# Both layers as one-level Strassen products, layer 0 for pairs of samples, layer 1 per sample

### What is the reference?

```python
# x (8, 512, 2048) f32; base weight (2048, 2048); LoRA rank 16; 8 layer-1 weights (2048, 2048)
def _L0_cond_ref(x, adapter_ids, base_weight, base_bias, lora_A_w, lora_B_w):
    result = jnp.einsum('bsd,od->bso', x, base_weight) + base_bias
    A = lora_A_w[adapter_ids]
    Bw = lora_B_w[adapter_ids]
    h = jnp.einsum('bsd,brd->bsr', x, A)
    return (result + jnp.einsum('bsr,bor->bso', h, Bw)).astype(x.dtype)

def _L1_cond_ref(x, weight, adapter_ids):
    return jnp.einsum('bsi,boi->bso', x, weight[adapter_ids])

x = x + _L0_cond_ref(x, itok_B_6_15, L0_cond_base_weight, ...)
x = x + _L1_cond_ref(x, L1_cond_weight, itok_B_3_7)
```

### What was edited?

Both layers become one-level Strassen products in the Winograd arrangement with seven block products. Layer 0 multiplies 2 x 2 blocks of the base weight (1024 x 1024, four units each) with a pair of samples as the columns; it runs for all four pairs first, in a loop written out in full, and Y goes to an internal HBM tensor. The block sums of the weight are made during the first pair by DMAs that accumulate into the raw buffer, and are written to HBM (`w0_made`) for the other pairs. The sums of x are made by such DMAs and by VectorE. The lines taken away are those of the functions printed above; of them the diff shows two. The h product now has A as the stationary operand and x as one of the streamed weight units, 4 units for each sample. Layer 1 then runs per sample with 28 units of 24 matmuls: blocks of Y are reloaded and combined by VectorE (`form_e`), the weight sums are made in four buffers T by VectorE (`sum_t`) and by accumulating DMAs (`add_t`), the identity is added to the diagonal by a DMA (`add_r`), and block products are combined by ScalarE and VectorE (`take`, `make`) between banks and SBUF. GpSimd computes nothing any more. Split layer-1 units stand in four buffers.

```diff
...
+    P1, P2, Q5, Q3, P6, P7, Q4 = range(7)
+    ORDER = ((0, 0), (0, 1), (1, 1), (1, 0))
+    UNITS = 36
+    FIRST = (0, 8, 12, 20, 24, 28, 32)
+    WINDOW = (0, 3, 6, 7)
+    HPOS = (1, 2, 4, 5)
+    NU = NP * UNITS
+    E_Q3, E_P7, E_P1, E_P6, E_P2, E_Q4, E_Q5 = range(7)
+    BANKS_OF = (2, 0, 0, 0, 2, 0, 2)
+    NV = NB * 28
...
+    B_OF = {P2: 0, Q3: 2, P7: 4, Q4: 6}
...
-        w_hi = [sb(f"w_hi{i}", [P, UK, CW], F32R) for i in range(2)]
-        w_in = [sb(f"w_in{i}", [P, UE], F32) for i in range(2)]
+        w_hi = [sb(f"w_hi{i}", [P, UK, CW], F32R) for i in range(3)]
+        w_lo = [sb(f"w_lo{i}", [P, UK, CW], F32R) for i in range(3)]
+        raw = [sb(f"raw{i}", [P, UE], F32) for i in range(2)]
...
+        T = [sb(f"T{i}", [P, UE], F32) for i in range(4)]
+        E0 = sb("E0", [P, 8, SH], F32)
+        E1 = sb("E1", [P, 8, SH], F32)
+        yc_hi, yc_lo = [], []
+        for i in range(2):
+            yc_hi.append(sb(f"yc_hi{i}", [P, 8, SH], F32R))
+            yc_lo.append(sb(f"yc_lo{i}", [P, 8, SH], F32R))
+        k_hi = [*w_hi, sb("w_hi3", [P, UK, CW], F32R)]
+        k_lo = [*w_lo, sb("w_lo3", [P, UK, CW], F32R)]
+        u3 = sb("u3", [P, 4, CW], F32)
+        e1 = sb("e1", [P, 4, CW], F32)
+        z = sb("z", [P, 4, CW], F32)
+        t7 = sb("t7", [P, 4, CW], F32)
+        ps = [ctx.enter_context(nc.psum_tensor(f"ps{i}", [P, 2, S], F32)) for i in range(4)]
+        h_ps = ps[3][:, 1, :]
+        w0_made = nc.dram_tensor("w0_made", (6, 4, P, UE), F32, kind="Internal").ap()
+        y_units = nc.dram_tensor("y_units", (NB, NG, P, UE), F32, kind="Internal").ap()
...
+            def load_w(n):
+                i = n % 2
+                if n in h_at:
+                    b, g = h_at[n]
+                    src = x_units[b, g]
+                else:
+                    j, p, q = at[n]
+                    c, g = ORDER[q]
+                    u = 2 * c + g
+                    if j == 0:
+                        src = (quarter(0, 0, c, g), quarter(0, 1, c, g), a11(c, g), quarter(1, 1, c, g),
+                               w0_made[2, u], a22(c, g), w0_made[3, u])[p]
+                        if p == Q5 and c == g:
+                            sp.wait_ge(w_saved[unit(0, P1, q) % 2], 16 * saves_of[unit(0, P1, q)])
+                        if p == P6:
+                            sp.wait_ge(w_saved[unit(0, Q5, q) % 2], 16 * saves_of[unit(0, Q5, q)])
+                        if p == P7 and c == g:
+                            sp.wait_ge(w_saved[unit(0, Q3, q) % 2], 16 * saves_of[unit(0, Q3, q)])
+                        if p == Q4:
+                            sp.wait_ge(w_saved[unit(0, P6, q) % 2], 16 * saves_of[unit(0, P6, q)])
+                    else:
+                        src = (a11(c, g), quarter(0, 1, c, g), w0_made[2, u], a22(c, g), w0_made[3, u],
+                               w0_made[4, u], w0_made[5, u])[p]
+                        if j == 1 and saved(0, p, c, g):
+                            sp.wait_ge(w_saved[unit(0, p, q) % 2], 16 * saves_of[unit(0, p, q)])
+                if n >= 2:
+                    sp.wait_ge(w_lo_done, n - 1)
+                    if saves_of[n - 2]:
+                        sp.wait_ge(w_saved[i], 16 * saves_of[n - 2])
+                sp.dma_start(raw[i][:, :], src).then_inc(w_loaded[i], 16)
...
+            def save_w(n):
+                j, p, q = at[n]
+                c, g = ORDER[q]
+                i = n % 2
+                sp.wait_ge(w_added[i], 16 * adds_of[n])
+                sp.dma_start(w0_made[(0, None, 2, 1, 3, 4, 5)[p], 2 * c + g], raw[i][:, :]).then_inc(w_saved[i], 16)
...
+            def load_t(b, i, weight, second):
+                c, g = i // 2, i % 2
+                if second:
+                    sp.wait_ge(k_lo_done, 28 * b + 4 * E_Q4 + i + 1)
+                elif b > 0:
+                    sp.wait_ge(k_lo_done, 28 * (b - 1) + 4 * E_Q5 + i + 1)
+                sp.dma_start(T[i][:, :], weight_units[bass.ds(weight, 1), 2 + c, g].rearrange("w p e -> (w p) e")
+                             ).then_inc(t_loaded[i], 16)
+            def load_r(b, part, i, weight):
+                c, g = i // 2, i % 2
+                r = 12 * b + 4 * part + i
+                if r >= 2:
+                    sp.wait_ge(t_summed, r - 1)
+                else:
+                    sp.wait_ge(w_lo_done, NU - 1 + r)
+                chunk, group = ((2 + c, 2 + g), (c, g), (c, 2 + g))[part]
+                sp.dma_start(raw[r % 2][:, :], weight_units[bass.ds(weight, 1), chunk, group].rearrange(
+                    "w p e -> (w p) e")).then_inc(r_loaded[r % 2], 16)
...
+            def load_s4(b):
+                if b > 0:
+                    sp.wait_ge(e_formed, 5 * b)
+                load_e0(b, 1, 0)
+                if b > 0:
+                    sp.wait_ge(yc_lo_done, 7 * b)
+                load_e1(b, 1, 1)
+                sp.wait_ge(e_formed, 5 * b + 1)
+                load_e1(b, 0, 0)
+                sp.wait_ge(e_formed, 5 * b + 2)
+                load_e1(b, 0, 1)
...
+            for b in range(NB):
+                weight = sp.value_load(ids[0:1, NB + b:NB + b + 1], min_val=0, max_val=N_WEIGHT - 1)
...
+                for i in range(2):
+                    load_r(b, 0, i, weight)
+                if b == 0:
+                    store_y(NP - 1, Q4, 0)
+                    store_y(NP - 1, Q4, 1)
+                for i in range(2, 4):
+                    load_r(b, 0, i, weight)
+                sp.wait_ge(yc_lo_done, 7 * b + 1)
+                load_e1(b, 1, 1)
+                if b > 0:
+                    for c in range(2):
+                        store_o(b - 1, 2, c)
+                        store_o(b - 1, 3, c)
+                for i in range(2):
+                    load_r(b, 1, i, weight)
+                sp.wait_ge(yc_lo_done, 7 * b + 2)
+                load_e1(b, 0, 0)
+                for i in range(2, 4):
+                    load_r(b, 1, i, weight)
+                sp.wait_ge(yc_lo_done, 7 * b + 3)
+                load_e1(b, 0, 1)
+                for i in range(2):
+                    load_r(b, 2, i, weight)
+                sp.wait_ge(yc_lo_done, 7 * b + 4)
+                load_e0(b, 1, 1)
+                for i in range(2, 4):
+                    load_r(b, 2, i, weight)
+                sp.wait_ge(yc_lo_done, 7 * b + 5)
+                load_e1(b, 1, 0)
+                for i in range(4):
+                    load_t(b, i, weight, True)
+                for c in range(2):
+                    store_o(b, 0, c)
+                if b < NB - 1:
+                    if b + 1 >= 2 and (b + 1) % 2 == 0:
+                        pass
+                    after = sp.value_load(ids[0:1, NB + b + 1:NB + b + 2], min_val=0, max_val=N_WEIGHT - 1)
+                    load_s4(b + 1)
+                    for i in range(4):
+                        load_t(b + 1, i, after, False)
+                for c in range(2):
+                    store_o(b, 1, c)
...
+            def add_r(b, part, i):
+                r = 12 * b + 4 * part + i
+                pool.wait_ge(r_loaded[r % 2], 16 * (r // 2 + 1))
+                pool.dma_start(diagonal(raw[r % 2]), ident.unsqueeze(1).broadcast_to([P, UK, P]), accum_op=ALU.add
+                               ).then_inc(r_added[r % 2], 16)
+            def add_t(b, i, weight):
+                c, g = i // 2, i % 2
+                pool.wait_ge(t_loaded[i], 16 * (2 * b + 2))
+                done = b * (2 if c == g else 1)
+                pool.dma_start(T[i][:, :], weight_units[bass.ds(weight, 1), c, g].rearrange("w p e -> (w p) e"),
+                               accum_op=ALU.add).then_inc(t_added[i], 16)
+                if c == g:
+                    pool.wait_ge(t_added[i], 16 * (done + 1))
+                    pool.dma_start(diagonal(T[i]), ident.unsqueeze(1).broadcast_to([P, UK, P]), accum_op=ALU.add
+                                   ).then_inc(t_added[i], 16)
...
+            def hi_w(n):
+                i = n % 2
+                act.wait_ge(w_loaded[i], 16 * (n // 2 + 1))
+                if n in at and n_adds(at[n][0], at[n][1], *ORDER[at[n][2]]):
+                    act.wait_ge(w_added[i], 16 * adds_of[n])
+                if n >= 3:
+                    act.wait_ge(w_used, n - 2)
+                nc.scalar.copy(w_hi[n % 3][:, :, :].rearrange(FLAT), raw[i][:, :]).then_inc(w_hi_done, 1)
...
+            def hi_k(b, p, i):
+                v = 28 * b + 4 * p + i
+                c, g = i // 2, i % 2
+                if p in (E_Q3, E_P1, E_P2):
+                    part = (E_Q3, E_P1, E_P2).index(p)
+                    r = 12 * b + 4 * part + i
+                    act.wait_ge(r_loaded[r % 2], 16 * (r // 2 + 1))
+                    if part < 2 and c == g:
+                        act.wait_ge(r_added[r % 2], 16 * n_r_added(r))
+                    src = raw[r % 2]
+                else:
+                    if p == E_P7:
+                        act.wait_ge(t_summed, 12 * b + i + 1)
```

(214 more changed lines are left out.)

889 lines of the change are left out of this document (490 added, 399 removed).

### What did one profiled run look like?

The page is one execution under the profiler, slowest core; times in us unless marked ns, Lnnn a source line. Parts: engine busy times, 40 slices in busy tenths (PEclk is TensorE's granted clock), DMA queues, the critical chain, the costliest instruction groups (busy, mean ns, idle before and its releaser), DMA issues.

```text
span 2888.0 us, 32659 instructions
## 1 busy us (share of the span) xinstructions
PE 2875.0 (100%) x12672; PEld 2379.8 (82%) x12672; DVE 888.0 (31%) x615; ACT 663.8 (23%) x480; POOL 334.8 (12%) x265
## 2 busy tenths in 40 slices
PE   8999999999999999999999999999999999999999
PEld 7888888888888888888888888888888888888887
DVE  4233332333223332233322333223322233223222
ACT  3222222222222222222222221222212222122211
POOL 1111101111111111111111111111111111111110
PEclk9999999999999999999999999999999999999999
DMA  5234332343322433224332243223442234322232
GB/s 181 98 118 146 134 108 93 117 145 134 109 99 110 147 133 109 105 103 157 125 107 105 104 159 132 104 97 113 150 141 103 91 124 139 142 102 91 102 124 79
DMA packets 67875, 345.29 MB, mean 120 GB/s; under 512 B 7444, under 2 KB 8596, under 8 KB 31636
## 3 DMA queue, kind: packets, MB, share of 16 engines
q1 hardware_dynamic: 49136, 311.45, 30.9%
q10 hardware_dynamic: 18724, 33.64, 3.2%
HBM read 311.50 MB, written 33.55 MB: 119 GB/s over the span
## 4 chain that ended last, share of the span: by engine, by line
PE 99%; DMA 0%; DVE 0%; ACT 0%; SPq 0%; POOL 0%; issue 0%
PE o_ps L571 16%; PE o_ps L570 16%; PE o_ps L569 16%; PE y_ps L543 16%; PE y_ps L545 16%; PE y_ps L544 16%; PE y_ps L552 1%; PE o_ps L497 1%; PE o_ps L498 1%; DMA w_in<-in_base_units 0%; DMA x_in<-in_x_units 0%; DVE w_lo L378 0%; ACT w_hi L262 0%; SPq L131 0%; SPq L135 0%; DVE o_st L444 0%
## 5 line engine op out<-in xcount | busy, mean ns | idle before, releaser
L378 DVE TENSOR_TENSOR w_lo<-w_in,w_hi 128x2048 fp32r<-128x2048 f32 x255 | 590.1, 2314 | 1540.3 <-ACT w_hi L262 1540.3
L262 ACT CAST w_hi<-w_in 128x2048 fp32r<-128x2048 f32 x255 | 486.9, 1910 | 1807.6 <-PE y_ps L545 772.9
L569 PE MATMUL o_ps<-w_hi,y_hi 128*128 128x512 f32 x2048 | 796.7, 389 | 0.0
L570 PE MATMUL o_ps<-w_lo,y_hi 128*128 128x512 f32 x2048 | 796.7, 389 | 0.0
L571 PE MATMUL o_ps<-w_hi,y_lo 128*128 128x512 f32 x2048 | 796.7, 389 | 0.0
L543 PE MATMUL y_ps<-x_hi,w_hi 128*128 128x512 f32 x2032 | 790.5, 389 | 1.0 <-DVE w_lo L378 1.0
L545 PE MATMUL y_ps<-x_hi,w_lo 128*128 128x512 f32 x2032 | 790.5, 389 | 0.0
L544 PE MATMUL y_ps<-x_lo,w_hi 128*128 128x512 f32 x2032 | 790.5, 389 | 0.0
L225 POOL TENSOR_TENSOR w_in<-w_in,strip 128x512 f32<-128x512 f32 x255 | 331.6, 1300 | 2509.0 <-DMA w_in<-in_base_units 1259.6
L570 PEld LDWEIGHTS o_ps<-w_lo,y_hi 128*128 128x128 f32 x2048 | 384.4, 188 | 79.9
L569 PEld LDWEIGHTS o_ps<-w_hi,y_hi 128*128 128x128 f32 x2048 | 384.4, 188 | 79.8
(11 more groups left out here) (28 smaller groups left out, 261.4 us busy)
## 6 DMA issues: line engine op xcount, KB each, us to landing
w_in<-in_weight_units SPq DMA_DIRECT2D x128, 1024.0 KB, 4.8
w_in<-in_base_units SPq DMA_DIRECT2D x127, 1024.0 KB, 4.8
out_y<-o_st ACTq DMA_DIRECT2D x128, 256.0 KB, 2.7
x_in<-in_x_units SPq DMA_DIRECT2D x28, 1024.0 KB, 6.5
b_in<-in_lora_b_rows SPq DMA_DIRECT2D x32, 256.0 KB
x_in<-in_x_units SPq DMA_DIRECT2D x16, 256.0 KB, 4.7
w_in<-in_base_units SPq DMA_DIRECT2D x4, 256.0 KB, 5.9
a_in<-in_lora_a_cols SPq DMA_DIRECT2D x8, 128.0 KB, 2.6
```

What stands on the lines that cost most here:

```text
L262: nc.scalar.copy(w_hi[g % 2][:, :, :].rearrange("p k o -> p (k o)"), w_in[g % 2][:, :]).then_inc(w_hi_done, 1)
L378: nc.vector.tensor_tensor(w_lo[g % 2][:, :, :].rearrange(flat), w_in[g % 2][:, :], w_hi[g % 2][:, :, :].rearrange(flat).bitcast(F32), ALU. ...
L569: nc.tensor.matmul(o_ps[m][:, :], y_hi[:, k, s], wh[:, r, :], start=(k == 0), stop=False)
L570: nc.tensor.matmul(o_ps[m][:, :], y_hi[:, k, s], wl[:, r, :], start=False, stop=False)
```

### How fast was the old version?

| what | value |
|---|---|
| median of 3 runs | 2889.97 us (2889.83 to 2890.72) |
| profiled execution: span | 2888.0 us |
| profiled execution: its own time | one of the three, not told apart |
| ScalarE busy | 663.8 us, 480 instructions |
| GpSimd busy | 334.8 us |
| HBM read, written | 311.50 MB, 33.55 MB |
| granted TensorE clock, mean | 1.000 |

### Did it help?

Slower: a run takes 14.9% more time than it did.

The kernel became slower: 3320.05 us (median of 4, 3316.54 to 3324.14) against 2889.91 us, a ratio of 1.149 with a 95% interval of 1.147 to 1.150. The forecast was 2870 us with a range to 3020.

A forecast was written before the change was run, and what follows sets the result against it. The prediction took the kernel before the change as bound by TensorE (2875.0 of 2888.0 us busy). It summed 2520 us of matmuls, 270 us at samples and 75 us elsewhere to 2865 us, put as 2870, range 2730 to 3020.

The forecast's parts named there:

- 350 us of matmuls: Both layers: seven products of eight remove 1536 of 12672 matmuls, 350 us less, leaving 2520 us.
- 345 us of stalls: Stalls added to 2520 us of matmuls: 270 us over eight samples in layer 1, 75 us for the rest.
- 270 us: Layer 1, eight samples: a 22 us stall at each sample's end plus about 12 us on the first units.
- 11136 matmuls: TensorE, both layers: 11136 matmuls remain and at 226 ns each take 2520 us.
- The chain of Y sums, reloads and weights behind them: Layer 1, sample's end: first new unit ready about 40 us after the last split, behind Y combinations, reloads and queued weights.
- About 18 us before TensorE runs dry: Layer 1, sample's end: the Y combinations start only after the last split, about 18 us before TensorE runs dry.
- its strongest risk: Accumulating DMAs take twice a plain load; first pair and T chain lose 60 to 120 us more, ending near 2960 us.
- The gap of 22 us: Layer 1, each sample's end: TensorE stalls 22 us until the first new unit is ready.
- 12 us in the first product: Layer 1, start of each sample: the first units wait on two raw buffers, about 12 us more.
- 30 us for the first pair of layer 0: Layer 0, first pair: loading, adding and writing back weights, over 4 MB per 10.9 us unit, loses about 30 us.
- some 45 for h units, start, transition and tail: Outside the sample boundaries and first-pair weight sums: h units, start, transition and tail cost about 45 us.
- 0.41 for slower: Whole kernel: chance 0.41 of slower by over 0.2%, against 0.54 faster and 0.05 within 0.2%.

### Why was the prediction wrong?

The prediction took 350 us of matmuls away and added 345 us of stalls, for 2870 us. The kernel took 3320 us against 2890 before. The main cause is TensorE starving at each change of sample in layer 1: gaps of 43 and 13 us at each of seven boundaries, 393 us. It was shown by a run whose order of loads was changed and in which two of the three Y sums with their reloads, and the accumulating DMAs for T (the buffers of weight sums), were left out: the 43 us gaps shrank to 2 to 3 us and the kernel took 2965 us, 355 us less, with all matmuls kept. The 13 us gaps stayed, at 14 to 15 us.

Of this starving the prediction had seen 270 us, so it is not the whole miss. The 457 us between its sum, 2865 us, and the span of 3322 us are: 123 us more at the boundaries; 165 us of slower matmuls, put at nothing; 113 us more idle time in layer 0, the transition and the tail (188 for 75); and 56 us of waits inside layer 1's products, put at nothing.

- **11136 matmuls: right in number, but "at 226 ns" was wrong, 165 us.** The step took the old pace for granted. In layer 1 the mean matmul took 244 ns, in layer 0 238 ns (busy time over number). Some 95 us of this come behind gaps, at the lower granted clock: some 380 matmuls started about 427 ns apart, and the switch costs a little more. So a gap costs its own length and then some microseconds of slow matmuls. About 60 us come from the other 10600 matmuls, which started 232 ns apart at a granted clock of 1.00, against 226.7 ns in the kernel before. They did so in every run, and with the DMA engines quiet or busy; why stays open.
- **The chain of Y sums, reloads and weights behind them, about 40 us: right.** It measured 42.7 us.
- **"About 18 us before TensorE runs dry": wrong, 8.6 us.** The prediction gives no working for its 18 us; it is about what four split units of 5.4 us leave after a cast and a split, so with nothing else to hold the last split. It is held by the accumulating DMAs: the last T block's diagonal add is issued 19.8 us after its accumulate (1692.6 and 1712.4 us) and the cast starts 6.4 us later still. With these DMAs left out the 18 us came back, and 119 us of time with them. A megabyte through GpSimd's queue, which carries the accumulating DMAs, occupied the DMA engines for 5.5 us (15.2% of the span for 91 MB), a plain one for 2.8: the prediction named just this, twice the cost, as its strongest risk, and still took 2870 us as the likeliest.
- **The gap of 22 us, 43 in fact: a link was missing.** The shorter lead makes 9.4 us of the difference and the chain's length 2.7; the other 9.1 us are the link. The prediction looked at when data are ready, not at when banks are free. VectorE works in order, and the old sample's output sums stand behind the new sample's first splits and T sums; TensorE waits 9.1 us for them with its first unit ready. Moving four instructions took that wait away: 3259 us, 61 us less, with nothing left out.
- **12 us in the first product: right.** 13 us were measured. TensorE waits there for a bank, but that is no cost of its own: the output sums that free it stand behind the fourth split, which waits for a raw buffer. With the four sums moved, waits of 11 to 13 us together remained, for weights.
- **30 us for the first pair of layer 0, and some 45 for h units, start, transition and tail: too little.** The first pair took about 457 us for 326 us of matmuls, at a DMA share of 0.87 (272 GB/s). Leaving the weight sums out took 75 us off, and all of that off the first pair. The other pairs took 354 us each, of which, in the last of them, 14.8 us idle and 13 us of slower matmuls: the h units carry only 8 matmuls for a megabyte of x, and TensorE waits 6 to 7 us around them twice in each of these pairs. The transition alone was a gap of 34.7 us.

The chances said 0.41 for slower; the range ended at 3020 us. What made it too narrow was that one boundary was summed from data arrivals alone, each link at its cheapest, and that slower matmuls had no term at all, though every gap brings some.

The arithmetic saved was real, but layer 1 needs about 152 us of matmuls per sample and took 223 to 228 us for them (the first sample apart). With the output sums made earlier and the next weights loaded first, which leaves nothing out, the time is 3220 us, still 330 us over the kernel before. What remains open is how far a version with all sums kept could go: a third raw buffer and Y sums formed one product earlier weren't tried.

### What carries over to other kernels?

When a change makes the bottleneck engine's units shorter, write down for one boundary of the outer loop every thing that its first instruction waits for: data, and also the free bank, with whatever an in-order engine does before it frees it. Sum that chain from the last instruction of the old iteration to the first of the new one, set it against the work that still stands ahead, and multiply by the number of iterations. Price work that moves onto accumulating DMAs at more than a plain transfer, and matmuls that follow a long gap at the lower clock. Read the pace of a gapless stream from the new kernel's own trace before relying on the old one's.

### What did the runs show of the hardware?

**The clock after a gap.** TensorE's matmuls after the 43 us gap that ends at 2003.08 us in the changed kernel, in order of time:

```profile
2003.08 0.77 PE L1087 MATMUL ps<-w_hi,yc_hi 128*128 128x512 f32 x1 [43.01 <-DVE u L941]
2003.64 0.63 PE L1089 MATMUL ps<-w_lo,yc_hi 128*128 128x512 f32 x1
2004.07 0.63 PE L1090 MATMUL ps<-w_hi,yc_lo 128*128 128x512 f32 x1
...
2008.34 0.59 PE L1087 MATMUL ps<-w_hi,yc_hi 128*128 128x512 f32 x1
2008.76 0.41 PE L1089 MATMUL ps<-w_lo,yc_hi 128*128 128x512 f32 x1
2009.01 0.39 PE L1090 MATMUL ps<-w_hi,yc_lo 128*128 128x512 f32 x1
2009.24 0.40 PE L1087 MATMUL ps<-w_hi,yc_hi 128*128 128x512 f32 x1
```

The second starts 0.56 us behind the first, the next twelve 0.43 us apart, and those behind them 0.23 us apart. The granted clock by stretch, in the gap and behind it:

```profile
1995.00:2003.00 8.00, 0.00 (x0) 0.00 (x0) 7.94 (x5) 1.71 (x1) 0.00 (x0) 0.50 0.51 157
2003.00:2007.00 4.00, 3.92 (x9) 3.17 (x10) 3.78 (x2) 0.19 (x1) 0.79 (x1) 0.50 0.95 339
...
2010.00:2014.00 4.00, 4.00 (x19) 3.23 (x18) 0.00 (x0) 0.18 (x1) 0.00 (x0) 1.00 0.95 226
```

0.50 is the level of 1.2 GHz and 1.00 that of 2.4 GHz. The Trainium skill, page "TensorE: Matmul & The Clock Gate", section "HAM oscillation — how this bites in real kernels", says that a wait for DMA between blocks of matmuls can throttle the clock so that each block starts slow; by that page, the trace agrees: the clock stood at 0.50 in the gap and for the first 13 matmuls or so behind it.

**The pace of a gapless stream.** At a granted clock of 1.00 the same 512-column matmuls started 226.7 ns apart in the kernel before and 232 ns apart in the changed one, in the longest stream 942 of them from 960.8 to 1179.5 us. The pace did not follow the DMA share there; no run shows what it comes from.

**Accumulating DMAs.** Over the changed kernel GpSimd's queue, which carries them, took 5.5 us of the DMA engines per megabyte against 2.8 for plain transfers. By the packets of the trace, those of 8 KB took 5.0 us per megabyte against 2.7 for plain ones of this size, and those of 512 B, which are the diagonal adds, 8.0 us. A diagonal add of 128 x 512 values took 6.4 us from its issue (1712.35 us) to the cast that waited for it (1718.71), where GpSimd's own addition of such a diagonal had taken 1.3 us in the kernel before:

```profile
L225 POOL TENSOR_TENSOR w_in<-w_in,strip 128x512 f32<-128x512 f32 x255 | 331.6, 1300 | 2509.0 <-DMA w_in<-in_base_units 1259.6
```
